# Two gated conv blocks on eight cores: the first copies, the warm-up and VectorE's first tile in another order

## The chip, the cores and the metric

One Trainium2 chip. The program runs on all eight cores, each with its own part of the input and the same weights. The metric is device time in microseconds of the slowest core. Engines: TensorE (PE), VectorE (DVE), ScalarE (ACT), GpSimd (POOL), SyncE (SP), and the DMA engines.

## What is computed

The input x is (4, 1024, 32, 32) in float32. Two layers follow one another; each is `x = x + block(groupnorm(x))`, with 32 groups of 32 channels, and each group is treated alone:

```
gx     = x in groups of 32 channels
x_h,x_w= w_hw applied to the row means and the column means of gx
gate   = gx * sigmoid(x_h) * sigmoid(x_w)
x1     = (gate - mean) / sqrt(var + eps) * gn_w + gn_b
br1    = prelu(conv3x3(gx)) + gx
br2    = prelu(conv3x3, dilation 2 (gx)) + gx
x2     = w_cat applied to (br1, br2)
x11    = softmax(mean of x1),  x21 = softmax(mean of x2)
weights= sum_c x11 * x2 + sum_c x21 * x1
block  = gx * sigmoid(weights)
```

## The kernel before

A core holds four tiles of 128 partitions (four groups of 32 channels) by 1024 pixels and passes each through two layers: eight steps, n = 0 to 7, `n.layer = n // 4`. Each engine has its own queue, written out by hand: a prologue list, a list that is run for n = 0 to 6 (entries that already stood in the prologue are left out), and an epilogue list. An entry `(stage, n)` issues that stage for tile n. Engines wait for each other by counting semaphores (`need(engine, name, n)`); within an engine everything runs in the order of its list, so an instruction that waits holds up all that is queued behind it.

The convolutions. Tile n is normalised (`normalise`, L405, GpSimd), rounded to float16 (`high`, L553, ScalarE), and the rest is kept as a second float16 (`low`, L417 on GpSimd, L834 on VectorE for tile 0). SP then copies both from on-chip memory to on-chip memory (`replicate`, L315), 16 copies for a tile: four groups g by four row shifts s, so that each group has its rows at four shifts in four blocks of 32 partitions. Twelve of them (s = 0, 1, 2) count on the semaphore `rep`, the last four (s = 3) on `rep_last`. A copy is 128 to 136 KB; copies of a tile wait for `low` (semaphore `l`) and, from tile 3 on, for the second branch's convolution three tiles earlier. One matmul takes the blocks at once: `conv_part(n, k, half, d)` (L985) is twelve matmuls of 512 columns for branch k, one half of the pixels and one column shift d. `conv(0, 2)`, `(2, 4)`, `(4, 6)` are the first branch (k = 0), `(6, 8)` and `(8, 12)` the second. The first branch uses three row shifts; for tiles 0 and 1 it takes 96 rows and waits for the first twelve copies alone, from tile 2 on it takes all 128 rows, of which the weights of the last 32 are zero, and waits for all sixteen.

The order at the start. SP issues the loads of x for tile 0 (two halves), the parameters, tile 1, `w_hw`, tile 2, `w_cat`, tile 3, and then the copies of tiles 0 and 1. TensorE does the sums for the means and variances (`mean_x` L1025, `var_x` L1032 and L1036), `hw_gates` (L1044, the product with `w_hw`), and between them plain matmuls on a tensor of ones (`warm_up`, L944), of which the last group of sixteen stands right ahead of tile 0's convolution. After two parts of it come `mean_x(3)` and `hw_gates(1)`, then the rest with `setup_shares` (L957, L962) and `var_x(3)` between the parts.

VectorE's `row_sums(n)` (L772, with L776) waits for the load of tile n and feeds `mean_x(n)`; `column_sums(n)` (L780) feeds ScalarE's `gate_input(n)` (L562), and that `hw_gates(n)`, whose result ScalarE's `gates(n)` (L572, tanh) makes into the gates. GpSimd multiplies by one gate (`gate_columns`, L435 and L442), VectorE by the other (`gate_rows`, L866), GpSimd makes the mean of it (`gate_mean`, L447), ScalarE squares it (`square_gate`, L579), GpSimd makes the deviation of it (`gate_rstd`, from L452 on). A branch's convolution goes through ScalarE (`slope1`, `slope2`, L588) and VectorE (`prelu1`, `prelu2`, L844). `setup_bases` (L694 to L756) makes constants from `setup_shares`; GpSimd's `scale_blocks` (L424, L425) reads them. In GpSimd's queue stand, for the first tiles: `gate_columns(0)`, `gate_columns(1)`, `totals(0)`, `gate_mean(0)`, `scale_blocks`, `gate_rstd(0)`, `scale_bases`, `totals(1)`, then `gate_mean(1)`, `gate_columns(2)`, `deviation(3)`, `normalise(3)`, `low(3)`, `gate_rstd(1)`, `totals(2)`, `gate_mean(2)` and so on.

Of the kernel before, what the change touches and what calls it, by code (L numbers as in the profile page):

```python
# [127 lines left out]
def run_steps(prologue, order, epilogue):  # L128

    ahead = set()
    for stage, n in prologue:
        stage(Inst(n))
        ahead.add((stage, n))
    for n in range(LAST):
        for stage, offset in order:
            if Inst(n + offset).live and (stage, n + offset) not in ahead:
                stage(Inst(n + offset))
    for stage, offset in epilogue:  # L140
        stage(Inst(LAST + offset))


def build(nc, x_in, par_in, hw_in, cat_in, out):
    with ExitStack() as ctx:
# [74 lines left out]
        def sm(name, n, width=1):  # L220
            if name not in SM:
                SM[name] = (sum(w for _, w in SM.values()), width)
            at, w = SM[name]
            assert at + w <= 48
            return small[:, n.n % 4, at:at + w]
# [48 lines left out]


        COPIES = [(g, s) for s in range(len(SHIFTS)) for g in range(G)]
        FIRST_BLOCKS = G * (len(SHIFTS) - 1)


# [18 lines left out]
            else:  # L298
                need(eng, "xnew", n.before)

        def replicate(eng, n):

            need(eng, "l", n)

            need(eng, "z2", n - REPS)

            eng.wait_ge(sem("pads"), HLS + 2 * REPS)
            src, dst = hl[n.n % HLS], rep[n.n % REPS]
            for g, s in COPIES:
                shift = SHIFTS[s]  # L310
                r0 = max(0, shift - 1)
                r1 = min(H, H + shift)
                at = LEAD + (r0 - shift + 1) * PITCH
                size = (r1 - r0) * PITCH
                eng.dma_start(  # L315
                    dst[s * CG:(s + 1) * CG, g, :, at:at + size],
                    src[g * CG:(g + 1) * CG, :, r0 * PITCH:r0 * PITCH + size],
                ).then_inc(sem(f"rep_last{n.n % REPS}" if s == len(SHIFTS) - 1 else f"rep{n.n % REPS}"), 16)
# [3 lines left out]
        @block.sync  # L322
        def _(sp):

            for half_sem, at in FIRST_HALVES:
                sp.dma_start(xin[0][:, at], x_in[0][:, at]).then_inc(sem(half_sem), 16)
            sp.dma_start(par[:], par_in).then_inc(sem("par"), 16)

            def load(n):
                sp.dma_start(xin[n.tile][:], x_in[n.tile]).then_inc(sem(f"load{n.tile}"), 16)  # L330

            def load_hw(n):
                sp.dma_start(w_hw[:], hw_in).then_inc(sem("w_hw"), 16)

            def load_cat(n):
                sp.dma_start(w_cat[:], cat_in).then_inc(sem("w_cat"), 16)

            def replicate_all(n):
                replicate(sp, n)

            def store(n):
                if n.layer == 1:
                    for i, (count, at) in enumerate(n.parts):
                        if n.n == LAST - 1:
                            sp.wait_ge(sem("fin_pool"), 1)
                        else:
                            sp.wait_ge(sem("fin"), count - TILES - (n.n == LAST))
                        sp.dma_start(out[n.tile][:, at], yout[n.tile][:, at]).then_inc(sem(f"store{n.tile}_{i}"), 16)

            run_steps([(load, 1), (load_hw, 0), (load, 2), (load_cat, 0), (load, 3), (replicate_all, 0), (replicate_all, 1)],  # L350
                      [(replicate_all, 2), (store, -2)],
                      [(store, -2), (store, -1), (store, 0)])

            for n in range(TILES, LAST + 1):
                for i, _ in enumerate(Inst(n).parts):
                    sp.wait_ge(sem(f"store{n % TILES}_{i}"), 16)

        @block.gpsimd
        def _(pool):
# [34 lines left out]
            def deviation(n):  # L394

                need(pool, "veps", n)
                g.tensor_tensor(sm("rs", n, 2), sm("veps", n, 2), nums[:, 0:2], ALU.pow).then_inc(sem("rs"), 1)  # L397
                need(pool, "rs", n)
                g.tensor_tensor(sm("nmr", n), sm("negm", n), sm("rs", n, 2)[:, 0:1], ALU.mult).then_inc(sem("nmr"), 1)  # L399

# [103 lines left out]
        def _(act):  # L504
# [77 lines left out]
            def slope_conv(n, k, parts):  # L582
# [3 lines left out]
                for count, at in parts:  # L586
                    act.wait_ge(sem(f"z{k + 1}"), count)
                    a.activation(slope[k][:, at], zps[k][:, at], ACT.Identity, bias=col("slope_b", la, k),  # L588
                                 scale=vec[f"a_b{k + 1}"][la]).then_inc(sem(f"slope{k + 1}"), 1)

            def slope1(n):
                slope_conv(n, 0, n.whole)

# [32 lines left out]
            def final(n, parts=None):  # L626

                if n.layer == 1:
                    act.wait_ge(sem("mty"), n.tile + 1)
                    y = yout[n.tile]  # L630
                    for count, at in parts or n.parts:
                        act.wait_ge(sem("xnew"), count)
                        a.activation(y[:, at], y[:, at], ACT.Identity, bias=mt[:, n.tile:n.tile + 1], scale=0.5 / GX).then_inc(sem("fin"), 1)  # L633

            run_steps([(square_x, 0), (high, 0), (square_x, 1), (high, 1), (square_x, 2), (gate_input, 0), (gates, 0),
                       (softmax_gn_b, 0), (high, 2), (scale_cat, 0), (gate_input, 1), (gates, 1), (gate_input, 2),
                       (square_x, 3), (slope1, 0), (slope2, 0), (square_gate, 0)],
                      [(slope2, -1), (gates, 1), (square_gate, 0), (square_x, 2), (exponent, -1),
                       (slope1, 0), (constant_terms, -1), (final, -2), (high, 2), (kappa, -1), (tanh_weights, -1),
                       (gate_input, 2)],  # L640
# [6 lines left out]
        def _(dve):  # L647
# [163 lines left out]
            def variance(n):  # L811

                need(dve, "var", n)
                if n.layer == 0:
                    v.tensor_scalar(sm("veps", n, 2), hps[:, VAR].broadcast_to([P, 2]), EPS / GX ** 2, None,  # L815
                                    ALU.add).then_inc(sem("veps"), 1)
                    return
                mean_scaled, square_scaled = (hps[:, MOMENTS.start + i:MOMENTS.start + i + 1] for i in range(2))
                need(dve, "gs", n - 4)
                need(dve, "q", n - 4)  # L820
                v.tensor_scalar(sm("negm", n), mean_scaled, -float(GX ** 2), None, ALU.mult).then_inc(sem("negm"), 1)
                need(dve, "negm", n)
                v.scalar_tensor_tensor(sm("var", n), sm("negm", n), mean_scaled, square_scaled, ALU.mult,
                                       ALU.add).then_inc(sem("var_x"), 1)
                dve.wait_ge(sem("var_x"), n.tile + 1)
                v.tensor_scalar(sm("veps", n, 2), sm("var", n).broadcast_to([P, 2]), 0.0, 4 * EPS, ALU.max,
                                ALU.add).then_inc(sem("veps"), 1)

            def low(n):
# [77 lines left out]
            def update(n, parts=None):  # L907
# [7 lines left out]
                for count, at in parts or n.parts:  # L915
# [5 lines left out]
                       (row_sums, 1), (pivot, 1), (low, 0), (moments, 1), (setup_scales, 0), (row_sums, 2), (variance, 1),  # L921
                       (setup_weights, 0), (mean, 2), (column_sums, 0), (setup_vectors, 0),
                       (variance, 2), (largest_cat, 0), (row_sums, 3), (setup_shares, 0), (column_sums, 1),
                       (column_sums, 2), (mean, 3), (gate_rows, 0), (prelu1, 0),
                       (setup_bases, 0), (variance, 3), (gate_rows, 1), (prelu2, 0), (setup_low_blocks, 0)],
                      [(prelu2, -1), (branch_sums, -1), (sum_second, -1), (logits, -1),
                       (row_sums, 2), (variance, 2), (softmax, -1), (sum_gate, -1), (prelu1, 0),
                       (column_sums, 2), (gate_rows, 1), (update, -1)],
# [7 lines left out]
        def _(pe):  # L936
# [28 lines left out]
            def conv_part(n, k, half, d):  # L965

                la = n.layer
                if half == 0 and d == 0:
                    if k == 0:
                        need_first_blocks(pe, n)  # L970
                    if k == 1 or n.n > 1:
                        need_last_block(pe, n)
                    if n.n == 0:
                        pe.wait_ge(sem("weights"), 1)
                    need(pe, f"pre{k + 1}", n - 1)
                row0 = CONV_BASE[k] + 1 + half * HROWS
                at = LEAD + row0 * PITCH + CONV_DX[k][d]

                used = P - CG if n.n < 2 and k == 0 else P
                passes = ((0, whi), (0, wlo), (1, whi))  # L980
                for p, (part, w) in enumerate(passes):
                    for g in range(G):
                        view = rep[n.n % REPS][0:used, g, part, at:at + (HROWS - 1) * PITCH + W]
                        rows = bass.AP(view.tensor, view.offset, [view.ap[0], [PITCH, HROWS], [1, W]])
                        ins = t.matmul(zps[k][g * CG:(g + 1) * CG, half * HALF:(half + 1) * HALF],  # L985
                                       w[0:used, la, k, d, :], rows,
                                       start=(d == 0 and p == 0), stop=(d == 2 and p == 2))
                if d == 2 and (half == 1 or k == 1 and len(n.parts) == 2):
                    ins.then_inc(sem(f"z{k + 1}"), 1)
# [80 lines left out]
            def weights(n, parts=None):  # L1070
# [3 lines left out]
                for count, part in parts or n.parts:  # L1074
                    pe.wait_ge(sem("wsum"), count)
                    for at in (slice(0, HALF), slice(HALF, NPIX)) if part == slice(0, NPIX) else (part,):
# [3 lines left out]
            first, second, third, fourth, fifth = conv(0, 2), conv(2, 4), conv(4, 6), conv(6, 8), conv(8, 12)  # L1080
            run_steps([(mean_x, 0), (var_x, 0), (setup_largest, 0), (mean_x, 1), (warm_up(zps[1], 8), 0), (var_x, 1),
                       (warm_up(zps[1], 5), 0), (mean_x, 2), (warm_up(zps[1], 12), 0), (var_x, 2),
                       (warm_up(zps[1], 3), 0), (hw_gates, 0), (warm_up(zps[1], 16), 0), (first, 0),
                       (second, 0), (mean_x, 3), (hw_gates, 1), (third, 0), (fourth, 0), (setup_shares, 0), (var_x, 3),
                       (fifth, 0),
                       (warm_up(wps, 4), 0)],
# [54 lines left out]
```

## Time and profile before

| what | value |
| --- | --- |
| device time, median of 3 runs | 142.85 us (142.16 to 143.19) |
| device time of the profiled execution | 142.56 us |
| its span, slowest core (core 1) | 140.8 us |
| busy on that core: PE, DVE, POOL, ACT | 121.8, 112.9, 96.7, 79.8 us |
| convolution matmuls (L985) | 64.6 + 38.0 us |
| DMA, mean over the span | 161 GB/s |

The span runs from the first to the last instruction on a core; the device time holds what lies around it too. PE, DVE, POOL, ACT and SP are the engines, PEld the weight loads of TensorE. "issue" in a wait is time in which nothing that the profile shows was awaited. The granted clock of TensorE is given as a share of 2.4 GHz.

### The profile page before, as it was taken

The numbers are of one execution on the slowest core, as the hardware profiler recorded it, in microseconds if no ns is written. First come the engines' busy times: TensorE is split into PE (matmuls) and PEld (weight loads), VectorE is DVE, ScalarE is ACT, GpSimd is POOL, SyncE is SP. The second block draws the span as 40 slices with busy tenths as digits, with TensorE's granted clock in tenths as the row PEclk, the third lists the DMA queues.
The fourth block names the chain that finished last, engine by engine and source line by source line (L and its number), as shares of the span: only waits on it lengthen the run. The fifth ranks groups of instructions, "written<-read, shape, count | busy, mean of one in ns | idle before, by whom it ended". The sixth has DMA issues, their size and how long they took to land.

```text
span 140.8 us, 3843 instructions; the slowest of 8 cores (139.0 to 140.8 us)
## 1 busy us (share of the span) xinstructions
PE 121.8 (87%) x1430; PEld 64.8 (46%) x1430; DVE 112.9 (80%) x229; ACT 79.8 (57%) x148; POOL 96.7 (69%) x174
## 2 busy tenths in 40 slices
PE   0139999999996998999999999999999995997930
PEld 0129998565443344444444444444444432544400
DVE  0769999879917999998999899999997956277870
ACT  5342349262526749747856685576746636094770
POOL 7760679995989989996799599859985953200030
PEclk9999999999999999999999999999999999999996
DMA  4898998998989038958973977579638945003006
GB/s 139 178 286 275 216 213 174 212 222 187 212 193 210 1 80 208 222 128 181 222 174 85 217 170 165 126 169 218 138 81 199 205 102 194 5 0 149 0 22 276
DMA packets 12130, 22.71 MB, mean 161 GB/s; under 512 B 2256, under 2 KB 4560, under 8 KB 12112
## 3 DMA queue, kind: packets, MB, share of 16 engines
q1 hardware_dynamic: 12112, 22.47, 65.7%
q8 instruction: 11, 0.18, 0.6%
q14 instruction: 7, 0.06, 0.2%
HBM read 2.96 MB, written 2.10 MB: 36 GB/s over the span
## 4 chain that ended last, share of the span: by engine, by line
PE 67%; POOL 11%; ACT 5%; issue 5%; DMA 5%; DVE 3%; SPq 1%; POOLq 0%; DVEq 0%; ACTq 0%
PE zps L985 36%; PE zps L944 9%; PE wps L1077 8%; DMA xin<-x_in 5%; PE wps L1066 5%; PE hps L1011 2%; POOL gate L442 2%; POOL hl L417 1%; PE sps L1044 1%; ACT slope L588 1%; PE zps L1077 1%; PE hps L1054 1%; ACT xin L633 1%; POOL small L397 1%; ACT junk L579 1%
## 5 line engine op out<-in xcount | busy, mean ns | idle before, releaser
L985 PE MATMUL zps<-rep,whi 128*32 128x512 f16 (+1 forms) x768 | 64.6, 384 | 1.9 <-issue 1.9
L985 PE MATMUL zps<-rep,wlo 128*32 128x512 f16 (+1 forms) x384 | 38.0, 383 | 0.0
L985 PEld LDWEIGHTS zps<-rep,whi 128*32 128x32 f16 (+1 forms) x768 | 20.7, 96 | 28.4 <-issue 9.5
L588 ACT ACTIVATE slope<-zps,slope_b,par 128x1024 f32<-128x1024 f32 (+1 forms) x17 | 19.3, 1144 | 11.9 <-PE zps L985 11.9
L844 DVE SCALAR_TENSOR_TENSOR pre<-zps,bias,slope 128x1024 f32<-128x1024 f32 (+1 forms) x17 | 20.7, 1218 | 4.5 <-ACT slope L588 4.5
L442 POOL TENSOR_TENSOR gate<-gx,colp 128x1024 f32<-128x1024 f32 x8 | 19.8, 2471 | 6.4 <-DVE pre L893 6.1
L417 POOL TENSOR_TENSOR hl<-gx,hl 128x1024 f16<-128x1024 f32 x7 | 14.5, 2068 | 0.7 <-ACT hl L553 0.2
L1077 PE MATMUL wps<-wsum,v_blk 128*128 128x512 f32 x28 | 13.8, 615 | 0.0
L985 PEld LDWEIGHTS zps<-rep,wlo 128*32 128x32 f16 (+1 forms) x384 | 10.3, 96 | 7.4
L579 ACT ACTIVATE junk<-gate,small 128x1024 bf16<-128x1024 f32 x8 | 9.2, 1146 | 7.1 <-POOL small L447 7.1
L866 DVE SCALAR_TENSOR_TENSOR gate<-thw,gate 128x1024 f32<-128x1024 f32 x8 | 12.5, 1558 | 0.9 <-POOL gate L442 0.9
L944 PE MATMUL zps<-ones_all 128*128 128x128 f32 x88 | 13.0, 310 | 0.0
L944 PEld LDWEIGHTS zps<-ones_all 128*128 128x128 f32 x88 | 12.2, 222 | 0.0
L397 POOL TENSOR_TENSOR small<-small,nums 128x2 f32<-128x2 f32 x8 | 6.6, 828 | 8.0 <-DVE small L815 7.6
L623 ACT ACTIVATE wps<-wps,small,half_tanh 128x1024 f32<-128x1024 f32 x7 | 8.2, 1177 | 5.0 <-PE wps L1077 4.9
L494 POOL TENSOR_SCALAR xin<-xin,mt 128x1024 f32<-128x1024 f32 x1 | 1.1, 1119 | 14.3 <-DVE xin L917 14.3
L893 DVE SCALAR_TENSOR_TENSOR pre<-pre,ratio 128x1024 f32<-128x1024 f32 (+1 forms) x9 | 10.5, 1164 | 0.0
L553 ACT ACTIVATE hl<-xin,small 128x1024 f16<-128x1024 f32 x4 | 5.0, 1240 | 9.5 <-POOL small L399 9.5
L452 POOL TENSOR_TENSOR small<-small,nums 128x1 f32<-128x1 f32 x8 | 7.4, 926 | 3.7 <-ACT junk L579 3.6
L904 DVE SCALAR_TENSOR_TENSOR wsum<-gate,small,pre 128x1024 f32<-128x1024 f32 x7 | 9.6, 1375 | 0.2
L1066 PE MATMUL wps<-hl,v_hi 128*128 128x512 f16 x28 | 9.5, 379 | 0.0
L1025 PE MATMUL hps<-small,mean_blk 128*128 128x1 f32 x8 | 1.8, 299 | 7.3 <-DVE small L776 7.3
(165 smaller groups left out, 219.7 us busy)
## 6 DMA issues: line engine op xcount, KB each, us to landing
rep<-hl SPq DMA_DIRECT2D x64, 136.0 KB, 3.1
rep<-hl SPq DMA_DIRECT2D x32, 131.8 KB, 2.9
rep<-hl SPq DMA_DIRECT2D x32, 127.5 KB, 3.1
xin<-x_in SPq DMA_DIRECT2D x3, 512.0 KB, 7.9
out<-xin SPq DMA_DIRECT2D x3, 512.0 KB, 3.1
xin<-x_in SPq DMA_DIRECT2D x2, 256.0 KB, 3.2
w_cat<-cat_in SPq DMA_DIRECT2D x1, 512.0 KB, 9.7
out<-xin SPq DMA_DIRECT2D x2, 256.0 KB, 3.0
```

The costliest lines, as they stand in the source:

```text
L417: g.tensor_tensor(dst[:, 1, :, 0:W], img(gx[n.n % 4][:]), dst[:, 0, :, 0:W], ALU.subtract).then_inc(sem("l"), 1)
L442: g.tensor_tensor(img(gate1[n.parity][:]), img(gx[n.n % 4][:]), cols, ALU.mult).then_inc(sem("gate1"), 1)
L579: a.activation(junk[1][:], gate[n.parity][:], ACT.Square, bias=sm("negmu", n), accum_out=sm("gsq", n)).then_inc(sem("sqg"), 1)
L588: a.activation(slope[k][:, at], zps[k][:, at], ACT.Identity, bias=col("slope_b", la, k), scale=vec[f"a_b{k + 1}"][la]).then_inc(sem(f"slop ...
L844: v.scalar_tensor_tensor(pre[k][:, at], zps[k][:, at], col("bias", n.layer, k), slope[k][:, at], ALU.add, ALU.max, accum_out=sums[:, i:i + ...
L866: v.scalar_tensor_tensor(img(gate[n.parity][:]), rows, 1.0, img(gate1[n.parity][:]), ALU.add, ALU.mult, accum_out=sm("gsum", n)).then_inc( ...
L893: v.scalar_tensor_tensor(pre[1][:, at], pre[1][:, at], col("ratio", n.layer, 1), pre[0][:, at], ALU.mult, ALU.add).then_inc(sem("pre_c"), 1)
L904: v.scalar_tensor_tensor(sum_of(n)[:, at], gate[n.parity][:, at], sm("u", n), pre[1][:, at], ALU.mult, ALU.add).then_inc(sem("wsum"), 1)
L944: t.matmul(bank[:, HALF:HALF + P], ones_all[:], ones_all[:], start=True, stop=True)
L985: ins = t.matmul(zps[k][g * CG:(g + 1) * CG, half * HALF:(half + 1) * HALF], w[0:used, la, k, d, :], rows, start=(d == 0 and p == 0), stop ...
L1066: ins = t.matmul(weights_bank(n)[:, at], w[:, n.layer], rows[:, half * HROWS:(half + 1) * HROWS, 0:W], start=(p == 0), stop=False)
L1077: ins = t.matmul(weights_bank(n)[:, at], v_blk[:, n.layer], sum_of(n)[:, at], start=False, stop=True)
```

## The change

- SP's copies of tile 0 are twelve in a list of their own (`FIRST_ON_SP`: eight of the first twelve and the last four); the four others (`FIRST_ON_ACT`) are issued by ScalarE, by a new stage `replicate_rest` after `square_x(1)`. SP's load of tile 3 stands behind its copies of tile 0.
- The last group of warm-up matmuls ahead of tile 0's convolution has two instead of sixteen.
- VectorE, after `column_sums(1)`: `mean(3)`, `prelu1(0)`, `setup_bases`, `gate_rows(0)`, `variance(3)`, `column_sums(2)`, `gate_rows(1)`, `prelu2(0)`; before, `column_sums(2)` and `gate_rows(0)` came ahead of `prelu1(0)`.
- ScalarE: `gate_input(2)` stands behind `slope2(0)`, ahead of `square_gate(0)`; `gates(2)` and `exponent(0)` stand in the prologue, so ahead of `square_gate(1)`.
- The first branch takes 96 rows for every tile and never waits for the last four copies.
- `veps` is written one column wide and read with a broadcast.

```diff
+        FIRST_ON_SP = [(0, 0), (1, 0), (0, 1), (1, 1), (2, 1), (3, 1), (0, 2), (1, 2)] + COPIES[-G:]
+        FIRST_ON_ACT = [(2, 2), (3, 2), (2, 0), (3, 0)]
...
-            for g, s in COPIES:
+            for g, s in copies or COPIES:
...
-                replicate(sp, n)
+                replicate(sp, n, FIRST_ON_SP if n.n == 0 else COPIES)
...
-            run_steps([(load, 1), (load_hw, 0), (load, 2), (load_cat, 0), (load, 3), (replicate_all, 0), (replicate_all, 1)],
+            run_steps([(load, 1), (load_hw, 0), (load, 2), (load_cat, 0), (replicate_all, 0), (load, 3), (replicate_all, 1)],
...
-                g.tensor_tensor(sm("rs", n, 2), sm("veps", n, 2), nums[:, 0:2], ALU.pow).then_inc(sem("rs"), 1)
+                g.tensor_tensor(sm("rs", n, 2), sm("veps", n).broadcast_to([P, 2]), nums[:, 0:2], ALU.pow).then_inc(sem("rs"), 1)
...
+            def replicate_rest(n):
+                replicate(act, n, FIRST_ON_ACT)
...
-            run_steps([(square_x, 0), (high, 0), (square_x, 1), (high, 1), (square_x, 2), (gate_input, 0), (gates, 0),
-                       (softmax_gn_b, 0), (high, 2), (scale_cat, 0), (gate_input, 1), (gates, 1), (gate_input, 2),
-                       (square_x, 3), (slope1, 0), (slope2, 0), (square_gate, 0)],
+            run_steps([(square_x, 0), (high, 0), (square_x, 1), (replicate_rest, 0), (high, 1), (square_x, 2), (gate_input, 0), (gates, 0),
+                       (softmax_gn_b, 0), (high, 2), (scale_cat, 0), (gate_input, 1), (gates, 1),
+                       (square_x, 3), (slope1, 0), (slope2, 0), (gate_input, 2), (square_gate, 0), (gates, 2), (exponent, 0)],
...
-                    v.tensor_scalar(sm("veps", n, 2), hps[:, VAR].broadcast_to([P, 2]), EPS / GX ** 2, None,
+                    v.tensor_scalar(sm("veps", n), hps[:, VAR], EPS / GX ** 2, None,
...
-                       (column_sums, 2), (mean, 3), (gate_rows, 0), (prelu1, 0),
-                       (setup_bases, 0), (variance, 3), (gate_rows, 1), (prelu2, 0), (setup_low_blocks, 0)],
+                       (mean, 3), (prelu1, 0), (setup_bases, 0), (gate_rows, 0), (variance, 3), (column_sums, 2),
+                       (gate_rows, 1), (prelu2, 0), (setup_low_blocks, 0)],
...
-                    if k == 1 or n.n > 1:
+                    if k == 1:
                         need_last_block(pe, n)
...
-                used = P - CG if n.n < 2 and k == 0 else P
+                used = P - CG if k == 0 else P
...
-                       (warm_up(zps[1], 3), 0), (hw_gates, 0), (warm_up(zps[1], 16), 0), (first, 0),
+                       (warm_up(zps[1], 3), 0), (hw_gates, 0), (warm_up(zps[1], 2), 0), (first, 0),
```

## Rows read from the trace of the kernel before

**Rows 1.** Chain of waits, core 1: start us, us, what; a matmul counts once per pass.

```profile
11.17 3.62 PE zps L944 x16
...
20.45 3.63 PE zps L944 x32
...
27.22 0.28 PE sps L1044 x2
27.50 2.75 PE zps L985 x47
...
36.84 0.19 POOL small L452
...
49.16 1.14 POOL small L452
...
55.39 0.38 PE hps L1036 x2
...
115.90 1.95 issue
```

**Rows 2.** Spans and granted clocks of cores 1 and 7.

```profile
core 1: 140.8 us, clock 0.991
...
core 7: 140.2 us, clock 0.989
```

**Rows 3.** SP's issues and landings: L330 issued after 3.6, L315 from 11.9, 18.4, all.

```profile
DMA to landing us min/median/max: 10.8/10.8/10.8
...
11.99 1.99 SPq L315 DMA_DIRECT2D rep<-hl  x3
...
18.43 3.10 SPq L315 DMA_DIRECT2D rep<-hl  x5
DMA to landing us min/median/max: 3.5/3.6/4.0
...
DMA to landing us min/median/max: 2.4/3.0/4.7
```

**Rows 4.** Timeline of ScalarE, core 1: start, us, instruction, [idle before <- releaser].

```profile
16.47 1.24 ACT L553 ACTIVATE hl<-xin,small 128x1024 f16<-128x1024 f32 x1 [5.11 <-POOL small L399]
...
25.68 0.35 ACT L562 ACTIVATE hwin<-xs,small 128x64 f32<-128x64 f32 x1 [1.03 <-DVE xs L780]
...
27.53 0.40 ACT L572 ACTIVATE thw<-sps,half_b_hw,small 128x64 f32<-128x64 f32 x1 [1.50 <-PE sps L1044]
...
29.21 1.20 ACT L588 ACTIVATE slope<-zps,slope_b,par 128x1024 f32<-128x1024 f32 x1
...
35.53 1.14 ACT L579 ACTIVATE junk<-gate,small 128x1024 bf16<-128x1024 f32 x1
```

**Rows 5.** Timeline of VectorE, core 1.

```profile
21.68 1.21 DVE L772 TENSOR_REDUCE xs<-xin 128x32 f32<-128x1024 f32 x1
...
23.58 3.87 DVE L780 TENSOR_REDUCE xs<-xin 128x32 f32<-128x1024 f32 x2
...
30.44 1.28 DVE L844 SCALAR_TENSOR_TENSOR pre<-zps,bias,slope 128x1024 f32<-128x1024 f32 x1 [0.82 <-ACT slope L588]
...
34.26 1.22 DVE L866 SCALAR_TENSOR_TENSOR gate<-thw,gate 128x1024 f32<-128x1024 f32 x1
```

**Rows 6.** Busy by stretch, core 1: five engines, PEclk, DMA share, GB/s.

```profile
9.00:12.00 3.00, 1.42 (x6) 1.42 (x7) 2.84 (x7) 2.36 (x3) 1.29 (x2) 1.00 1.04 316
...
19.00:21.00 2.00, 2.00 (x20) 2.00 (x19) 1.90 (x7) 0.38 (x2) 1.28 (x2) 1.00 1.00 214
```

**Rows 7.** Who waited for whom, core 1: us in total, times, longest.

```profile
PE hps L1054 <- issue: 1.2, 1, 1.2
```

**Rows 8.** Busy by stretch, TensorE alone, core 7.

```profile
113.00:119.00 6.00, 5.97 (x84) 1.00 0.62 174
```

**Rows 9.** TensorE's last group on core 1, and the stretch after (columns as rows 6).

```profile
133.09 1.96 PE L1077 MATMUL zps<-pre,v_blk 128*128 128x512 f32 x4
...
138.00:139.00 1.00, 0.00 (x0) 0.00 (x0) 0.00 (x0) 0.00 (x0) 0.00 (x0) 0.65 0.97 385
```

More of the change, by code:

```diff
@@ L299, in need_x, with replicate @@
                 need(eng, "xnew", n.before)
-        def replicate(eng, n):
+        def replicate(eng, n, copies=None):
             need(eng, "l", n)
@@ L825, in variance @@
                 dve.wait_ge(sem("var_x"), n.tile + 1)
-                v.tensor_scalar(sm("veps", n, 2), sm("var", n).broadcast_to([P, 2]), 0.0, 4 * EPS, ALU.max,
+                v.tensor_scalar(sm("veps", n), sm("var", n), 0.0, 4 * EPS, ALU.max,
                                 ALU.add).then_inc(sem("veps"), 1)
```

## The prediction

> **What bounds the kernel now.** I read the chain of waits first. On the slowest core TensorE (PE) carries it to about 34 us. From 36.84 us, where GpSimd begins `gate_rstd(0)` (L452), it is GpSimd's fixed order until ScalarE squares tile 4, and TensorE starts `var_x(4)` at 55.39 us; behind that the chain is TensorE's alone but for one stall of 1.95 us at 115.90, before tile 7's convolution [rows 1]. So I take two things as the levers: the time of L452 for tile 0, since everything up to `var_x(4)` hangs on it and TensorE is then full, and the stall near the end. A microsecond lost at L452 should come out as a microsecond at the end.
>
> The sum is made against this execution: 140.8 us of span on the slowest core [rows 2] and 142.56 us of device time, so 1.76 us lie around the span; 142.56 is 0.3 below the median of the runs, 142.85.
>
> **Warm-ups, 16 to 2.** The sixteen take 3.63 us, 20.45 to 24.08 [rows 1]; fourteen fewer take 3.18 off, and TensorE could begin tile 0 at about 20.9, if the first twelve copies have landed. SP starts them at 11.99 and then one every 0.63 us (five in 3.10, the last one's own 0.59 in it) [rows 3]. Before, the twelfth starts at about 19.0 and lands 3.6 later, 22.6. With four on ScalarE, SP's eighth starts at 16.5 and lands near 20.1. ScalarE's four should cost 4 x 0.63 = 2.5 us of its queue from 11.99; behind them `high(1)` starts only at 16.47 [rows 4], so this is hidden, and would be up to 1.1 us an issue. The first two parts of the convolution then end near 23.8. What comes next on TensorE is not free to follow: `mean_x(3)` needs tile 3, and `hw_gates(1)` needs `column_sums(1)` of VectorE (DVE), queued behind `row_sums(3)`. Both hang on the load of tile 3.
>
> **The load of tile 3, moved behind twelve copies.** Before, it was issued with the other loads, near 4 us, and took 10.8 [rows 3], so it was there by 15, long before `row_sums(3)` ran at 21.68 [rows 5]. Now it starts at 11.99 + 12 x 0.63 = 19.55. From below: it lands no faster than the fastest copy of the whole run, 2.4 us, at 21.95. From above: 10.8, at 30.4. I take a copy issued at that time, 3.6, and add for its four times larger size 1.0 to 1.8 (512 KB at the 316 and the 214 GB/s of two stretches, less 0.64 for a copy's 136 KB [rows 6]): 4.8, landing at 24.35. VectorE waits there for 2.7 us, and queued behind it are `column_sums(1)`, `mean(3)`, `prelu1(0)`, the constants and the gates.
>
> At the first copies the trace and a rule meet. SP starts a copy every 0.63 us while the DMA engines show a share of 1.00 and 214 GB/s [rows 6], so either the issuing or the engines could be the limit. The Trainium skill (DMA: Bandwidth & Descriptors, "Issuing engines are not separate DMA queues") says that transfers from several engines share the same sixteen DMA engines, and that a second issuer saves issue time alone. By it the time would be 146.8, a rival below; by my reading of the pace it is the 146.0 of the sum.
>
> **VectorE's new order.** Let S be the start of `row_sums(3)`; before, S = 21.68 and L452 came at 36.84, S + 15.16. Now, step by step:
> - `row_sums(3)`, `setup_shares` and `column_sums(1)` end at S + 3.84 (23.58 plus half of the 3.87 of two column sums, less 21.68) [rows 5]; ScalarE's `gate_input(1)` starts at S + 4.0 as before and takes 0.35 [rows 4].
> - `hw_gates(1)` takes 0.28 [rows 1], so the third convolution part starts at S + 4.7; half of the 2.75 us for 48 matmuls, and 0.2 until the last one is out, and the first branch is done at S + 6.3.
> - On ScalarE the tanh came 0.31 after `hw_gates(1)` started and `slope1(0)` 1.68 after the tanh (27.53 to 29.21) with `gate_input(2)` and `square_x(3)` between them [rows 1, 4]; without the first of these it is free by S + 6.3 too. `slope1(0)` starts there and `prelu1(0)` 1.23 after it (29.21 to 30.44) [rows 4, 5]: S + 7.55, against S + 8.76 before. This is what the new order wins: 1.2 us.
> - `prelu1(0)` and `setup_bases` take 3.82 (30.44 to 34.26) [rows 5]: S + 11.37. The shares that the bases read follow the third part, which comes at S + 4.7 in place of S + 5.82, 1.1 earlier; so they hold the bases up by 0.1 at most.
> - `gate_rows(0)` with its accumulator 1.3, `variance(3)` 0.1 and `column_sums(2)` 1.94 [rows 5]: S + 14.7. Before, the first and the last of these ran in the time in which VectorE waited for the convolution. Now that gap, 3.7 us from S + 3.84, is empty and they stand behind.
> - `gate_input(2)`, now ahead of `square_gate(0)` on ScalarE, waits for that column sum: S + 15.2; squaring 1.2 more and a hand-over of 0.1 [rows 4]: **L452 at S + 16.5.**
>
> So the order alone costs 1.34 us at L452, and the break-even is S = 20.34, 0.8 us after the load is issued. With S = 24.35, L452 comes at 40.85: **+4.0 us**. With the fastest landing it is 38.45, +1.6; with the slowest, 46.9, +10.
>
> Moving `exponent(0)` ahead of `square_gate(1)` takes away a wait of VectorE before the softmax, but TensorE's next part still waits for `square_gate(1)`, `slope1(1)` and the constant terms, and `square_gate(1)` for GpSimd's mean after L452, so I count nothing; if that wait did set the pace, it would be worth at most the 1.2 us for which TensorE stood there before [rows 7]. One column instead of two in `veps`, broadcast at its reader, leaves instructions of the same count: nothing, either way below 0.1 each.
>
> **Three row blocks.** The first branch no longer waits for the last four copies of a tile, 4 x 0.63 = 2.5 us; 96 rows in place of 128 cost TensorE the same. Only where TensorE stood for them is it worth anything: 1.95 us on core 1. But the time is that of the slowest core: core 7 has a span of 140.2 and in the same stretch is busy 5.97 of 6 us [rows 2, 8]. So the maximum falls by 0.6 (bounds: 0, if core 7's like leads, and 1.95). The second branch's wait lies 4 us later and is covered.
>
> **Sum.** 142.56 + 4.0 - 0.6 = **146.0 us**, 2.2% slower than the median. Its own range is 143.6 (landing in 2.4) to 147.2 (landing in 5.4, and no gain near the end: L452 at 41.45, +4.6).
>
> **Rivals.**
> - *The load lands early*, about 2.4 us after issue as the fastest copies do. L452 +1.6, end -0.6: 143.6. For it: in the calm middle of the run copies land fast. Against: copies of that stretch take 3.5 to 4.0 [rows 3], and the load is larger. 15%.
> - *GpSimd wins the delay back* (the other side, not slower). In its chain the same small product (L452) takes 0.19 us for tile 0 and 1.14 for tile 1 [rows 1], when VectorE is at work beside it. If VectorE's work now falls elsewhere, such a hit saves 0.95; four gone give 3.8, and the time is 142.2. It decides from 3.4 us won back. Against: VectorE has no less to do, so hits may as well be added. 13%.
> - *The DMA engines, not the issuing, limit the copies.* ScalarE's four then stand 2.5 us ahead of the load, less the 1.7 us that the load itself took there before (512 KB at 316 GB/s): landing 0.8 later, 146.8. For it: the share of 1.00 [rows 6]. Against: copies issued from 18.4 on land in 3.5 to 4.0 [rows 3], so no line builds up. 12%.
> - *TensorE's clock falls.* Between the second part's end, 23.8, and the third's start, S + 4.7 = 29.05, TensorE has 5.3 us with some 0.6 us of small products. After its idle start, eight warm-ups took 3.62 us where sixteen later took 3.63 [rows 1]: 1.2 against 2.4 GHz for the same matmuls. And after its last group, begun at 133.09 and over at 135.05, the granted clock is 0.65 in the stretch from 138 to 139 [rows 9]: it fell within 4 us of rest. If it falls in the gap, 3.6 us at the lower level put parts three and four 1.8 later, and with them the shares and, nearly, the bases, 1.7: 147.7; if all 2.75 us of both parts run low, 148.7. The Trainium skill says (TensorE: Matmul & The Clock Gate, "What's actually happening") that the throttled state is the default and activity lifts it; a rule against removing warm-ups ahead of a gap, with which these two rows agree. 22%.
>
> **How the numbers follow.** Main case 38%, early load 15%, GpSimd 13%, DMA engines 12%, clock 22%. Predicted is the main case, 146.0. The range leaves out most of GpSimd's case and the far end of the clock's: 143.2 to 148.4. About 1%, 1.4 us, is what a measurement of this kernel can tell from no change. Slower by more: main, engines and clock, 72%. Within: the early load and part of GpSimd's case, 20%. Faster by more: GpSimd with more hits gone than I counted, 8%.
>
> **What the new profile would show.** VectorE's L772 for tile 3 waiting for the DMA of x and starting near 24.4 (not 21.7); TensorE's tile 0 starting near 21 and then standing before L1025 and L1044; `prelu1(0)` near 31.9; L452 near 40.9; L1036 near 59.4; no stall before tile 7's first part. I am wrong if L772 starts before 22.5, if L452 comes less than 2 us later than 36.84, or if L452 is late and L1036 is not.

## The result, and the profile after

The changed kernel takes 151.31 us (median of 4 runs, 149.80 to 153.17) against 142.61 for the kernel before on the same chip (4 runs, 142.16 to 143.19): 1.057 times the time of before, 95% interval 1.048 to 1.067. 146.0 was predicted, with a range of 143.2 to 148.4: the direction was right, the size was not, and the time lies outside the range. The profiled execution is the shortest of the four, 149.80 us, 7.24 longer than that of before. Some executions of any kernel fall into a slower state, here the one of 153.17 us, and every ratio in this text leaves them out.

Line numbers move by 3 up to L588 of the kernel before and by 6 from L594 on: L452 is now L455, L772 L778, L985 L991, L1036 L1042, L1054 L1060. I call the start of `row_sums(3)` S, as the prediction does.

Spans and granted clocks of the cores; before, core 1 had 140.8 and 0.991 [rows 2]:

```profile
core 0: 146.6 us, clock 0.970
core 1: 147.8 us, clock 0.949
...
core 6: 148.0 us, clock 0.937
```

All eight cores are longer by 6.6 to 9.0 us, and TensorE's clock, 0.989 to 0.998 before, has 0.970 or less on all of them. The chain of waits on the slowest core, 6 (start us, us, what), the counterpart of [rows 1]:

```profile
13.24 0.82 SPq L318
...
20.79 6.89 DMA xin<-x_in
27.71 1.23 DVE xs L778
29.61 1.77 DVE xs L786
32.59 4.99 PE zps L991 x42
...
47.32 0.94 PE hps L1017 x4
48.25 2.68 PE zps L991 x18
50.94 2.67 PE wps L1072 x6
...
65.69 1.32 PE wps L1072 x6
...
122.60 6.76 PE zps L991 x120
```

Up to 34 us the chain used to be TensorE's. Now it runs from SP's copies through the load of tile 3, 6.89 us, into VectorE's row sums. The next piece, the third and fourth parts of tile 0, takes 4.99 us where it took 2.75; later the same six products (L1072) take 2.67 at 50.94 and 1.32 at 65.69. At the bottom, tile 7's first parts follow without the stall of 1.95. The timelines of core 6, one line or a few from each engine in the order of time:

```profile
12.46 2.63 ACTq L318 DMA_DIRECT2D rep<-hl x4
16.82 1.24 ACT L556 ACTIVATE hl<-xin,small 128x1024 f16<-128x1024 f32 x1 [4.58 <-POOL small L402]
...
20.79 0.59 SPq L333 DMA_DIRECT2D xin<-x_in  x1
...
22.42 0.41 PE L991 MATMUL zps<-rep,whi 96*32 96x512 f16 x4 [0.91 <-DMA rep<-hl]
...
27.71 1.22 DVE L778 TENSOR_REDUCE xs<-xin 128x32 f32<-128x1024 f32 x1 [5.59 <-DMA xin<-x_in]
...
29.20 0.58 PE L1031 MATMUL hps<-small,mean_blk 128*128 128x1 f32 x2 [3.89 <-DVE small L782]
31.90 0.69 PE L1050 MATMUL sps<-hwin,w_hw 128*128 128x64 f32 x2 [2.11 <-ACT hwin L565]
...
36.56 1.28 DVE L850 SCALAR_TENSOR_TENSOR pre<-zps,bias,slope 128x1024 f32<-128x1024 f32 x1 [5.12 <-ACT slope L591]
...
38.82 0.16 DVE L700 TENSOR_SCALAR p<-wps 128x2 f32<-128x2 f32 x1 [0.97 <-PE wps L968]
...
46.16 0.19 POOL L455 TENSOR_TENSOR small<-small,nums 128x1 f32<-128x1 f32 x1 [1.97 <-ACT junk L582]
...
65.31 0.38 PE L1042 MATMUL hps<-small,var_blk 128*128 128x2 f32 x2
```

The four copies on ScalarE cost 2.63 us and are hidden, as was said. Then the predicted signs come one by one, all later: VectorE waits 5.59 us for the DMA of x, TensorE stands before L1031 and L1050, `prelu1(0)` is at 36.56 (31.9 was predicted), L455 at 46.16 (40.9), L1042 at 65.31 (59.4). At L700 VectorE waits another 0.97 for the shares, where 0.1 at most was predicted. The stretches of core 6 (five engines, PEclk, DMA share, GB/s):

```profile
24.00:28.00 4.00, 1.32 (x24) 0.44 (x16) 0.29 (x1) 1.00 (x4) 3.92 (x3) 0.87 1.05 261
28.00:32.00 4.00, 0.68 (x3) 0.60 (x3) 3.35 (x7) 0.35 (x1) 0.65 (x1) 0.50 1.07 205
32.00:36.00 4.00, 4.00 (x38) 1.71 (x42) 0.00 (x0) 2.21 (x4) 2.69 (x3) 0.50 1.07 195
...
48.00:52.00 4.00, 4.00 (x29) 1.38 (x29) 2.74 (x7) 0.67 (x4) 3.70 (x11) 0.50 0.04 9
```

TensorE, with 1.32 and then 0.68 us of work in 4, is granted half its clock, 1.2 GHz, through the third and fourth parts; this fall shows on all eight cores. A second one, from 47 on, is there on cores 1 and 6, the two slowest, and in part on core 2.

### The profile page after: what moved, and what is told of

Its sections match the earlier page's. It is cut to its first block, busy times and chain, and to the rows that moved or that the text cites. A ratio compares the mean times of both kernels' runs of the same rounds, so it can differ in the third digit from the quotient of the medians.

```text
span 148.0 us, 3788 instructions; the slowest of 8 cores (146.6 to 148.0 us)
## 1 busy us (share of the span) xinstructions
PE 124.8 (84%) x1402; PEld 63.8 (43%) x1402; DVE 111.5 (75%) x229; ACT 80.2 (54%) x148; POOL 93.5 (63%) x174
## 4 chain that ended last, share of the span: by engine, by line
PE 65%; DVE 12%; DMA 8%; SPq 6%; ACT 4%; issue 2%; POOL 1%; DVEq 0%; ACTq 0%
PE zps L991 39%; PE wps L1083 9%; DMA xin<-x_in 8%; PE wps L1072 6%; SPq L318 5%; PE hps L1017 3%; DVE xs L786 2%; PE sps L1050 2%; DVE gate L872 2%; DVE pre L850 1%; PE hps L1060 1%; ACT slope L591 1%; PE zps L1083 1%; ACT xin L639 1%; PE zps L1072 1%
## 5 line engine op out<-in xcount | busy, mean ns | idle before, releaser
L991 PE MATMUL zps<-rep,whi 96*32 96x512 f16 (+1 forms) x768 | 67.1, 399 | 0.9 <-DMA rep<-hl 0.9
L991 PE MATMUL zps<-rep,wlo 96*32 96x512 f16 (+1 forms) x384 | 39.5, 400 | 0.0
L991 PEld LDWEIGHTS zps<-rep,whi 96*32 96x32 f16 (+1 forms) x768 | 21.1, 99 | 29.6 <-issue 10.7
L850 DVE SCALAR_TENSOR_TENSOR pre<-zps,bias,slope 128x1024 f32<-128x1024 f32 (+1 forms) x17 | 20.7, 1218 | 12.2 <-ACT slope L591 12.2
L591 ACT ACTIVATE slope<-zps,slope_b,par 128x1024 f32<-128x1024 f32 (+1 forms) x17 | 19.4, 1144 | 14.3 <-PE zps L991 14.3
L445 POOL TENSOR_TENSOR gate<-gx,colp 128x1024 f32<-128x1024 f32 x8 | 18.9, 2356 | 8.3 <-DVE pre L899 8.0
L991 PEld LDWEIGHTS zps<-rep,wlo 96*32 96x32 f16 (+1 forms) x384 | 10.5, 98 | 8.2 <-issue 1.1
L1031 PE MATMUL hps<-small,mean_blk 128*128 128x1 f32 x8 | 2.0, 323 | 11.0 <-DVE small L782 11.0
L455 POOL TENSOR_TENSOR small<-small,nums 128x1 f32<-128x1 f32 x8 | 7.4, 929 | 5.5 <-ACT junk L582 5.5
L400 POOL TENSOR_TENSOR small<-small,nums 128x2 f32<-128x2 f32 x8 | 5.6, 706 | 7.9 <-DVE small L821 7.9
L950 PE MATMUL zps<-ones_all 128*128 128x128 f32 x60 | 10.5, 343 | 0.0
L1072 PE MATMUL wps<-hl,v_hi 128*128 128x512 f16 x28 | 10.4, 414 | 0.0
L950 PEld LDWEIGHTS zps<-ones_all 128*128 128x128 f32 x60 | 9.7, 252 | 0.0
```

The source lines that it names most:

```text
L445: g.tensor_tensor(img(gate1[n.parity][:]), img(gx[n.n % 4][:]), cols, ALU.mult).then_inc(sem("gate1"), 1)
L850: v.scalar_tensor_tensor(pre[k][:, at], zps[k][:, at], col("bias", n.layer, k), slope[k][:, at], ALU.add, ALU.max, accum_out=sums[:, i:i + ...
L950: t.matmul(bank[:, HALF:HALF + P], ones_all[:], ones_all[:], start=True, stop=True)
L1072: ins = t.matmul(weights_bank(n)[:, at], w[:, n.layer], rows[:, half * HROWS:(half + 1) * HROWS, 0:W], start=(p == 0), stop=False)
```

## The experiments

Theory: the late landing of tile 3 holds up VectorE, and TensorE, which rests meanwhile, loses its clock. Rivals: VectorE's new order, or the fewer warm-ups, carry the loss. The table holds S, the distance from S to L452 (its line in that kernel), both as means over the eight cores, and the ratio to the kernel before, measured beside each.

| kernel | S | S to L452 | ratio (95%) |
|---|---|---|---|
| before | 22.1 | 15.1 | 1 |
| changed | 26.8 | 18.5 | 1.057 (1.048 to 1.067) |
| e1 changed, load early | 22.1 | 16.3 | 1.003 (1.000 to 1.007) |
| e2 before, copies and load as changed | 28.1 | 16.4 | 1.046 (1.038 to 1.053) |
| e3 changed, rest of TensorE filled | 27.6 | 16.4 | 1.047 (1.040 to 1.053) |
| e4 before, three row blocks | 22.2 | 15.4 | 0.993 (0.990 to 0.995) |
| e5 before, new order | 22.0 | 17.4 | 1.023 (1.019 to 1.028) |
| e6 changed, load after twelve | 26.3 | 19.5 | 1.057 (1.052 to 1.061) |
| e7 changed, sixteen warm-ups | 28.1 | 18.8 | 1.069 (1.062 to 1.075) |
| e8 first attempt at a faster kernel | 22.2 | 15.2 | 1.008 (1.005 to 1.011) |
| e9 second attempt | 22.2 | 14.9 | 0.996 (0.992 to 1.000) |
| e10 as e6, nothing behind the load | 25.0 | 19.4 | 1.047 (1.039 to 1.055) |
| e11 third attempt | 22.0 | 15.7 | 1.000 (0.996 to 1.004) |

**The load put back.**

```diff
-(load_cat, 0), (replicate_all, 0), (load, 3), (replicate_all, 1)]
+(load_cat, 0), (load, 3), (replicate_all, 0), (replicate_all, 1)]
```

> The changed kernel with the load of tile 3 back ahead of the copies, as before; all else of the change stays. If the late landing is the cause of the loss (and brings the falling clock with it): row_sums(3) on VectorE starts at 21.7 without a wait for the DMA, L455 comes 16.5 later at about 38.2 (1.3 to 1.6 later than before, the price of VectorE's new order alone), TensorE rests for some 2 us instead of 8 and keeps its clock: 143.3, between 142.5 and 144.5. If the fewer warm-ups or the new order carry most of the loss, the time stays above 147, and L455 above 42.

1.003 in place of 1.057: this one line carries nearly the whole loss. Core 6, VectorE and GpSimd:

```profile
21.61 1.21 DVE L778 TENSOR_REDUCE xs<-xin 128x32 f32<-128x1024 f32 x1
...
37.94 0.19 POOL L455 TENSOR_TENSOR small<-small,nums 128x1 f32<-128x1 f32 x1 [1.94 <-ACT junk L582]
```

S is back at 21.61 as in [rows 5], and L455 comes 16.33 later: the 16.5 of the prediction's order, to 0.2. No core loses its clock before 36 us. On seven of eight it falls later, though: on cores 0, 2, 4 and 5 at 39 to 40 us, and on 1, 3 and 7 behind a rest of TensorE ahead of the constants of tile 0, as on core 7 (PE busy, PEclk, DMA share, GB/s):

```profile
44.00:48.00 4.00, 1.16 (x19) 1.00 0.43 83
48.00:52.00 4.00, 4.00 (x16) 0.57 0.00 0
```

What this costs shows between cores: from L455 to L1042 it is 18.98 on core 6, which has no such fall, and 20.50 on core 7: 1.5 us, and as much on cores 1 and 3. The four that fall at 39 to 40 take 19.0 to 19.1, so there a fall costs next to nothing.

**The load moved in the kernel before.** The copies are split as in the changed kernel (`FIRST_ON_SP`, `FIRST_ON_ACT`, `replicate_rest`), and:

```diff
-(load_cat, 0), (load, 3), (replicate_all, 0), (replicate_all, 1)]
+(load_cat, 0), (replicate_all, 0), (load, 3), (replicate_all, 1)]
```

> The kernel before with two parts of the change alone: four of the first copies on ScalarE, and the load of tile 3 behind SP's twelve. Sixteen warm-ups, the old order and four row blocks stay. If the late landing is the cause: row_sums(3) starts near 27.5 as in the changed kernel, L452 15.2 later at 42.7, TensorE rests 6 us ahead of the third part and its clock falls: 149.5, between 148 and 151.5. If the order of VectorE and the missing warm-ups carry most of the loss: below 146.

1.046: with the old order and sixteen warm-ups most of the loss is there. S is 28.1 and L452 at 44.4 (42.7 expected, so 1.7 more for landing and clock). All cores have half the clock, or 0.55, from 32 to 36, and none falls again behind 40. Core 6, VectorE and then the stretch (columns as in the last fence):

```profile
28.66 1.22 DVE L777 TENSOR_REDUCE xs<-xin 128x32 f32<-128x1024 f32 x1 [6.31 <-DMA xin<-x_in]
...
32.00:36.00 4.00, 3.14 (x26) 0.50 1.08 197
```

The split of the copies is in this kernel too, but e1 has it as well, with the load early, and does not have the loss.

**TensorE's rest filled.**

```diff
-(second, 0), (mean_x, 3), (hw_gates, 1), (third, 0)
+(second, 0), (warm_up(zps[1], 18), 0), (mean_x, 3), (warm_up(zps[1], 9), 0), (hw_gates, 1), (third, 0)
```

> The changed kernel with 27 more warm-up matmuls, 18 ahead of mean_x(3) and 9 ahead of hw_gates(1), which occupy TensorE where it stood from about 24.5 to 31.9; all else as changed, the load late. If the fall of the clock costs time by itself: granted clock 1.0 from 26 to 36, the third and fourth parts at 0.40 us a group of matmuls in place of 0.64, L455 about 2 earlier at 44.2, the end 2 earlier: 149.3; 147.5 if the second fall at 48 goes too. If VectorE's lateness alone sets the end and the clock is beside the path: 151.3, unchanged, with L455 at 46.

Core 6 (columns as in the last fence):

```profile
28.00:32.00 4.00, 3.88 (x35) 1.00 1.04 199
32.00:36.00 4.00, 3.72 (x57) 1.00 1.08 202
```

The clock stays, and from S to L455 it is 16.4 where the changed kernel has 18.5 and the early load 16.3: the first fall of the clock is worth 2.2 us at L455. At the end that does not come out clearly: 150.15 us, 1.047 against 1.057, with intervals that overlap. The load landed 0.8 later than in the changed kernel, and on five cores the clock now falls behind the rest ahead of the constants: they take 20.5 from L455 to L1042, the two without any fall 18.9 to 19.0.

**Three row blocks alone.**

```diff
-if k == 1 or n.n > 1:
+if k == 1:
-used = P - CG if n.n < 2 and k == 0 else P
+used = P - CG if k == 0 else P
```

> The kernel before with the three row blocks of the first branch alone. By the prediction's term: the stall ahead of tile 7's convolution goes on every core that had one, 0.6 us less on the slowest core: 142.0 (between 141.0 and 142.6). If no core that sets the end stands there: 142.6, unchanged. If the wait for the last four copies also held TensorE at other tiles: below 141.

142.15 against 143.28, 0.993 (0.990 to 0.995): a gain of 1.0 us, within its bounds. On core 1, which stood for 1.95 there [rows 1], TensorE is now busy throughout:

```profile
113.00:119.00 6.00, 6.00 (x99) 1.00 0.51 152
```

**The new order alone.** The prologues of VectorE and ScalarE as in the change's diff (without `replicate_rest`), nothing else.

> The kernel before with the new order of VectorE and ScalarE alone (prelu1(0) ahead of the gate product, column_sums(2) behind it, gate_input(2) behind slope2(0)); sixteen warm-ups, SP's copies, the early load and four row blocks stay. By the prediction's step: row_sums(3) stays at 21.6, L452 comes 16.5 later in place of 15.2, at 38.2, and the end 1.3 later: 144.6, 1.010 of before. If the new order also makes TensorE rest ahead of the constants of tile 0, as the changed kernel with the early load shows (2.8 us at 44.6 in place of 1.2, and the clock at half after it on most cores): 145.0 to 146 and granted clocks below 0.985. If those falls came from the fewer warm-ups: no fall, 144.0 to 144.6.

1.023, 3.3 us where the sum had 1.3, and with falls of the clock. Two things add to the 1.3. From S to L452 it is 17.4, not 16.5: with sixteen warm-ups TensorE is itself still busy with tile 0 (it starts at 23.8 to 25.3) when `hw_gates(1)` could go; with two, in the kernel with the early load, it starts at 22.2 to 23.2. That 1.0 is what the fewer warm-ups, with the split copies, are worth to the new order. And behind L452 TensorE rests longer before the constants of tile 0, on five of the eight cores, two of which then lose their clock; core 6:

```profile
48.27 0.35 PE L1054 MATMUL hps<-small,half_blk 128*128 128x1 f32 x2 [2.84 <-issue]
48.48 3.66 PE L1077 MATMUL wps<-wsum,v_blk 128*128 128x512 f32 x4
```

Before it stood 1.2 there on core 1 [rows 7]; the four products behind it, which take 1.96 in the trace of before, take 3.66, so the clock fell. The three other cores lose it earlier, at 41 us.

**The copies back on SP, the load after twelve.**

```diff
-replicate(sp, n, FIRST_ON_SP if n.n == 0 else COPIES)
+replicate(sp, n, COPIES[:FIRST_BLOCKS] if n.n == 0 else COPIES)
-(replicate_all, 0), (load, 3), (replicate_all, 1)]
+(replicate_all, 0), (load, 3), (replicate_last, 0), (replicate_all, 1)]
```

> The changed kernel with ScalarE's four copies back on SP: SP issues the twelve first copies, then the load of tile 3, then the last four. All else as changed. The load is issued at the same time (20 to 20.8), with twelve copies ahead of it in place of sixteen. If the DMA engines were full and the four copies more stood ahead of the load: its landing takes 4.4 to 5.2 in place of 5.5 to 6.9, VectorE's L778 for tile 3 starts near 25, L455 near 43, and the time is 149 (147.5 to 150). If a load of this size takes 5.5 to 6.9 there whatever stands ahead of it: L778 stays at 26 to 27.7 and the time at 151.

1.057, no gain. The DMA lines for the copies that SP issues from 16 on, core 6, in the changed kernel and then in this one, each as min/median/max:

```profile
DMA to landing us min/median/max: 4.8/4.9/5.0
```

```profile
DMA to landing us min/median/max: 2.7/2.8/2.9
```

So ScalarE's four did make a line before the DMA engines, and 2.1 us of it had not drained when the load was issued. Yet the load, issued at 19.8 to 21.0, takes 4.9 to 7.6 here (mean 5.9) and 5.5 to 6.9 in the changed kernel (mean 6.1): it hardly depends on what stands ahead of it. The Trainium skill (DMA: Bandwidth & Descriptors, "Issuing engines are not separate DMA queues") says that a second issuing engine saves the issue time alone, and the 2.8 and 4.9 agree: the copies are issued sooner, but tile 0 starts on TensorE at 22.4 in place of 22.7 in the mean.

The earliest landing is also given back, by something that the sum did not hold. Core 3, VectorE and GpSimd:

```profile
24.81 1.22 DVE L781 TENSOR_REDUCE xs<-xin 128x32 f32<-128x1024 f32 x1 [2.83 <-DMA xin<-x_in]
...
26.36 2.30 DVE L735 TENSOR_TENSOR x<-x,e 128x2 f32<-128x2 f32 x1
...
26.30 2.34 POOL L448 TENSOR_TENSOR gate<-gx,colp 128x1024 f32<-128x1024 f32 x1
```

A product of 128x2 (L726 before: 0.25 us) takes 2.30 here, until GpSimd's large product ends at 28.64. With it `hw_gates(1)` comes 6.3 after S on this core, and 4.2 on core 4, which landed 3.3 later without the hit. Six of this kernel's cores have such a hit (1.13 to 2.30), three of the changed kernel's (0.62 to 0.94), none of before's.

**The load with nothing behind it.** As the last kernel, and

```diff
 def replicate_last(n):
+    sp.wait_ge(sem("load3"), 16)
     replicate(sp, n, COPIES[-G:])
```

> The changed kernel with twelve copies on SP, then the load of tile 3, and SP waits for its landing before the last four copies and those of tile 1: nothing stands behind the load, and the copies ahead of it land in 2.5 to 3.0. If copies issued behind the load take DMA time from it: landing 4 to 5 on every core in place of 4.9 to 7.6, VectorE's L781 for tile 3 at 24 to 25.5, time 148 to 150. If the load has a time of its own at that place: 4.9 to 7.6 again, and the time 151.5.

The load now takes 4.0 to 5.4 us (mean 4.5): the copies issued behind it had cost it 1.4, ScalarE's ahead of it 0.2. The time, 1.047 (1.039 to 1.055), is not clearly better than that of the changed kernel: five cores run into GpSimd's product (1.87 to 2.27 us) and have a clock of 0.50 to 0.65 from 32 to 36. The three without this hit reach `hw_gates(1)` at 28.3 to 29.2 and have spans of 143.3 to 144.5 in this one execution, the longest of its four; the other five, 145.9 to 150.5. On one of the three, core 1, with S earlier than was predicted, the clock falls all the same, as on all eight cores (VectorE, then the stretch, columns as above):

```profile
23.89 1.22 DVE L782 TENSOR_REDUCE xs<-xin 128x32 f32<-128x1024 f32 x1 [2.02 <-DMA xin<-x_in]
...
28.00:32.00 4.00, 3.67 (x34) 0.58 0.93 215
```

**Sixteen warm-ups again.**

```diff
-(warm_up(zps[1], 2), 0), (first, 0)
+(warm_up(zps[1], 16), 0), (first, 0)
```

> The changed kernel with sixteen warm-up matmuls again in place of two; all else as changed. If the fewer warm-ups gain nothing and cost nothing, since the third part waits for the late load anyway: tile 0 starts near 24, 1.5 later, the rest ahead of the third part is shorter by as much, the clock still falls in it: 151, within 1. If the missing warm-ups are why the clock falls: clock 1.0 through 28 to 36 and 149. If the earlier start was worth its 3.18 us: 153 or more.

1.069, some 1% above the changed kernel, with intervals that overlap. The clock falls on every core all the same, so the missing warm-ups are not its cause. But S is 1.3 later here (the load lands 7.0 to 7.5 us after its issue), which is most of that 1%. The other kernel with sixteen warm-ups and the late load, e2, has 6.8 to 7.7. Why is not settled, so the warm-ups' own price with the late load isn't either.

**Three attempts at a faster kernel.** All start from the kernel before with three row blocks. The first takes VectorE's new order, but with `square_gate(0)` ahead of `gate_input(2)` (`gates(2)` and `exponent(0)` stay where they were before):

> The kernel before with the three row blocks and VectorE's new order, but square_gate(0) on ScalarE ahead of gate_input(2), so that L452 no longer waits for the column sums of tile 2. If the wait that costs the 1.34 us is this one: L452 at 35.7 to 36.5 (21.7 + 14.0, or GpSimd's own products of the bases), 0.5 to 1 earlier than before: 141 to 142, 0.985 to 0.993 of before. If the column sums behind the gate product cost TensorE its time all the same, by hw_gates(2) and the gates of tile 1: 143 to 144.

1.008 (1.005 to 1.011): missed. L452 is 15.2 after S, no earlier than before, since with sixteen warm-ups `hw_gates(1)` waits for TensorE itself. TensorE rests 1.74 before the constants, and `var_x(4)` comes 20.3 or more after L452, where it came 18.6 before. The second adds the split copies and the two warm-ups, with the old orders and the early load; the third moves one square besides:

```diff
-(gate_input, 1), (gates, 1), (gate_input, 2), (square_x, 3), (slope1, 0)
+(gate_input, 1), (square_x, 3), (gates, 1), (gate_input, 2), (slope1, 0)
```

> The kernel before with three parts of the change: four of the first copies on ScalarE, two warm-ups, three row blocks. The load of tile 3 and the orders of VectorE and ScalarE stay as before. If the new order is what takes back the gain of these three (it costs 2.3 us at L452 by itself, 1.3 with the two warm-ups): no fall of the clock, L452 at 36 to 37, the stall near the end gone: 141.3 to 142.3, 0.986 to 0.993 of before. If the rest of TensorE after fewer warm-ups lowers its clock without the new order too: above 143.

> As the kernel with the three parts (copies on ScalarE, two warm-ups, three row blocks), and square_x(3) on ScalarE between gate_input(1) and the gates of tile 1, so that slope1(0) does not wait for it. If slope1(0) is held by ScalarE's own queue: it starts 0.5 to 1 earlier than with the three parts alone, L452 too, and the time is 140.7 to 141.7. If the gates of tile 1 or the column sums of tile 2 hold the chain: the same time as with the three parts alone, within 0.4.

They give 0.996 (0.992 to 1.000) and 1.000 (0.996 to 1.004): both missed. In the second, core 1:

```profile
45.23 0.35 PE L1059 MATMUL hps<-small,half_blk 128*128 128x1 f32 x2 [2.03 <-issue]
45.45 3.65 PE L1082 MATMUL wps<-wsum,v_blk 128*128 128x512 f32 x4
```

L452 comes 0.6 earlier than with the row blocks alone (mean 37.1 against 37.7) and the constants 0.5, but TensorE is done with what stands ahead of them 1.2 earlier. So it rests 2.0 there instead of 1.2, and six cores lose their clock, without the new order: the four products behind take 2.8 in the mean in place of 1.95, and `var_x(4)` is at 56.5 against 56.3. What two of the three parts gain is lost in this one place. In the third attempt `slope1(0)` starts at 29.9 in the mean, 29.4 in the second, so ScalarE's square was not what held it. The three row blocks alone have the lowest ratio, 0.993, though the interval of the second attempt overlaps with theirs.

## Why the prediction was wrong in size

The mechanism was the predicted one: the late load, VectorE's fixed order, L452, the end. The terms, as means over the cores (in the profiles L452 moved by 8.1 us, `var_x(4)` by 8.6, the span by 7.6; 142.56 + 7.6 = 150.1 against 149.8 measured):

- **Load of tile 3: the step that failed first.** It had an issue at 19.55 and a landing in 4.8, S = 24.35. Measured: issue at 20.1 to 21.1, mean 20.7 (on core 6 the twelve copies went at 0.69 us each, not 0.63), landing in 5.5 to 6.9, mean 6.1, S = 26.8: 1.1 later by the issue and 1.3 by the landing. So S moved by 4.7 in place of 2.7. 4.8 is about what a load takes there with nothing behind it (4.0 to 5.4, e10); I had asked what stands ahead of it, and the copies that follow cost it 1.4. The rival in which the DMA engines limit the copies had a true premise, a line before the engines, but put its 0.8 on ScalarE's four copies ahead of the load, which cost it 0.2.
- **TensorE's clock: left out of the sum as a rival at 22%, it came true on every core.** This is the second step that failed. Its price, 1.7 to 2.7, was right: 2.2 at L455. What failed was its chance. With S at 24.35 the rest is 5.3 us; with the load as it is, TensorE has 2.0 us of work in 8 on core 6, and the two rivals are not independent: whatever delays the load lengthens the rest. In e10 even an S as early as the predicted one does not keep the clock: cores 1 and 4 have S at 23.9 and 24.1 and fall at 28.6 and 28.0. That the throttled clock is the default and activity lifts it, as the Trainium skill has it (TensorE: Matmul & The Clock Gate, "What's actually happening"), agrees with the 0.50 of these stretches.
- **VectorE's order: right at L452, blind behind it.** S + 16.5 was S + 16.3 with the load early, 1.2 over before. But "a microsecond lost at L452 should come out as a microsecond at the end" left out that the new order also delays what the constants of tile 0 wait for: 8.8 from L455 to L1060 on core 0, where before had 7.9. The prediction counted nothing for the moves around `square_gate(1)`; it now comes 5.7 after L455 on core 0, where it came 4.4 after L452. The rest before the constants grew to 2.84, and behind that rest some cores of e1, e3 and e5 lose their clock and 1.5 us. In the profile of the changed kernel none of the five cores with this rest does; core 0:

```profile
53.47 0.35 PE L1060 MATMUL hps<-small,half_blk 128*128 128x1 f32 x2 [2.84 <-issue]
53.68 1.96 PE L1083 MATMUL wps<-wsum,v_blk 128*128 128x512 f32 x4
```

  Its second falls, on cores 1, 2 and 6, begin earlier, at 46.9 to 47.4, and from L455 to L1042 these cores take 19.0 to 19.2, the others 18.9 to 19.0: at most 0.2 more.
- **Warm-ups.** TensorE began at 21.7 to 23.0, not 20.9: the last of the first twelve copies land 4.9 after their issue on core 6, not 3.6. As predicted, nothing came of it, since the third part waits for the load.
- **Three row blocks:** 0.6 was expected, 1.0 measured.
- **Hits by GpSimd:** the rival had them as a gain, on GpSimd's side. They came as a loss, on VectorE: one small product of 0.62 to 0.94 us on three cores of the changed kernel.

So the sum with the measured terms is 4.7 for the load, 1.2 for the order, 2.2 for the clock with a few hits, 0.4 more up to `var_x(4)`, and 1.0 back near the end: 7.5. Two more runs of the changed kernel, 151.18 and 151.44 us, are 1.4 and 1.6 above the profiled one. Their granted clocks are 0.936 to 0.951 on seven and on six of the eight cores, a level that in the profiled run only cores 1 and 6 have, those with a full second fall. So more second falls would fit the difference, but no trace of those runs was taken.

## What to carry to other kernels

A load that an in-order engine waits for goes ahead of the copies, not among them: it is held up by what is queued behind it as well, and everything on that engine, its neighbours and TensorE's clock are late with it. A gap that one delay opens on TensorE is a second term of the sum, to be added wherever the first applies and not set beside it as a rival. And an earlier step pays only if the next join is earlier too; otherwise the time saved is rest, and rest can cost clock.

## What the runs showed of the hardware

- A VectorE product of two 128x2 operands in SBUF waited for the end of a GpSimd product of 128x1024: 2.30 us in place of 0.25. The Trainium skill (SBUF — State Buffer, "SBUF: two separate sides") says that these two share a port pair that the first comer holds for its whole instruction, and this trace agrees to 0.02 us.
- Four copies moved to a second queue raised the landing of the last of SP's first copies from 2.8 to 4.9 us, and the line had not drained when the load was issued, 6 us after the last of the four.
- A load of 512 KB took 4.0 to 5.4 us to land with copies ahead of it alone, and 4.9 to 7.6 with copies issued behind it as well.
- In e9, rests of 2.0 us ahead of one small group of products were followed by half the clock on six of seven cores (those four products 3.65 us in place of 1.96 on core 1). It is not a rule: of the five cores of the changed kernel that rested 2.84 at the same place none lost it, and none did after the 1.2 us rest of the kernel before.
